# Fused two-layer language-model tower: 128 + 64 feature split in retention, full-block tails in the mixer, other PSUM banks in the second attention

### What does this kernel compute?

```python
# token mixer, one of 4 layers
h = _layernorm(x, g, bt)
uv = h @ Wi.T + bi
u, v = (uv[..., :D], uv[..., D:])
uc = _dwconv_causal(u, cw, cb)
delta = jax.nn.softplus(uc @ wd.T + bd_)
Bm = uc @ wB.T + bB_
Cm = uc @ wC.T + bC_
y = _selective_scan(uc, delta, Bm, Cm)
y = y * jax.nn.sigmoid(v)
return x + (y @ wo.T + bo)

# retention: H = 6 heads, DQK = 128, DV = 64
Q = _xpos((x @ Wq).reshape(B, T, H, DQK), 1.0)
K = _xpos((x @ Wk).reshape(B, T, H, DQK), -1.0)
V = (x @ Wv).reshape(B, T, H, DV)
#   _xpos: concat([x1 * cos_a - x2 * sin_a, x1 * sin_a + x2 * cos_a])
scores = jnp.einsum('bihd,bjhd->bhij', Q, K) * DQK ** (-0.5)
scores = scores * _decay_mask(T)[None]
out = jnp.einsum('bhij,bjhv->bihv', scores, V)
# ... group norm over (DV, T) of each head
return normed * jax.nn.silu(x @ Wg) @ Wo

# second attention: 12 heads of 16
qkv = x @ qkv_w.T + qkv_b
attn = jax.nn.softmax(jnp.einsum('bhnd,bhmd->bhnm', q, k) * scale, axis=-1)
return jnp.einsum('bhnm,bhmd->bhnd', attn, v) @ proj_w.T + proj_b
```

### Which lines change?

In the mixer, `two_projections` makes the u and v (or delta and B) products together: the last 64 output features of both come out of one full 128-column weight block, which leaves them in opposite partition halves for the second product, and the 64-row products stand in three pairs. ACT then reads bank a + 2 in two half-partition pieces instead of one full piece. In retention the features are 128 + 64 as in the mixer, two heads are handled as a pair (first halves of both heads in one block, second halves in another), the two sequences lie in separate banks, and scores are summed over two 64-row products. DVE multiplies 1,024 columns at once by cosine and by sine, and POOL subtracts and adds. The scale and shift of the group norm and the layer norm move from DVE to ACT, and a pair's last products run in the next group's step. In the second attention, values and projection go through bank 2, the group's transposes through banks 6 and 7 at unit 5, and the waits move to just before the next use of those banks. The core of the diff:

```diff
         gnb = rw(P, NCH)
         ra = carve(arena, 0)
-        qk = [[ra(P, N) for _ in range(2)] for _ in range(2)]
-        swp = [ra(P, N) for _ in range(2)]
+        qk = [[ra(P, GB, 2, S) for _ in range(2)] for _ in range(2)]
+        sins = ra(P, GB, 2, S)
         vt = ra(P, GT, HV)
-        gate = ra(P, NCH, N)
-        pm = [ra(P, GB, MW) for _ in range(H0)]
+        gate = [ra(P, NCH, N) for _ in range(2)]
+        pm = [ra(P, GB, 2, MW) for _ in range(2)]
         oT = ra(P, NCH, N)
         ng = ra(P, NCH, N)
...
+            def rotary_sum(g, par, p, w):
+
+                n = 2 * NCH * g + 2 * p + w
+                pool.wait_ge(s_rot, 2 * n + 2)
+                for c, op in ((0, ALU.subtract), (1, ALU.add)):
+                    x = qk[w][(par + p) % 2][:, :, c, :]
...
+            def rotary(g, par, p, w):
+
+                n = 2 * NCH * g + 2 * p + w
+                src = banks[:, 2 * (1 - w):2 * (1 - w) + 2, :].rearrange("p b (c t) -> p (b c) t", c=2)
...
+                for dst, table in ((qk[w][(par + p) % 2], rot_cos[w]), (sins, rot_sin[w])):
+                    dve.tensor_tensor(dst.rearrange("p b c t -> p (b c) t"), src, tab(table), ALU.mult).then_inc(s_rot, 1)
...
+            def apply_mask(g, par, p, b):
+
+                pair = NCH * g + p
+                dve.wait_ge(s_sp, 2 * pair + b + 1)
+                if not isinstance(g, int) or pair >= 2:
+                    dve.wait_ge(s_pv, pair - 1)
+                dve.tensor_tensor(pm[(par + p) % 2][:, b, :, :], banks[:, 6:8, 0:MW], mask[:, 2 * p:2 * p + 2, :],
+                                  ALU.mult).then_inc(s_pm, 1)
...
+            def gated(g, par):
+
+                dve.wait_ge(s_gn, GN_STEPS * (g + 1))
+                dve.wait_ge(s_vge, 7 * g + 3)
+                dve.tensor_tensor(ng, ng, gate[par], ALU.mult).then_inc(s_ng, 1)
...
+            def pieces(a, n):
+
+                lower, upper = slice(0, DV), slice(DV, P)
+                first, second = (lower, upper)[n], (upper, lower)[n]
+                return ((slice(0, P), slice(0, P), slice(0, 2), 0, banks[:, a:a + 2, n * S:(n + 1) * S]),
+                        (lower, first, slice(2, 3), 1, banks[first, a + 2:a + 3, 0:S]),
+                        (upper, second, slice(2, 3), 1, banks[second, a + 2:a + 3, S:2 * S]))
...
-                    for k, blk_ in enumerate(blocks):
-                        act.activation(upad[:, blk_, TAPS - 1:], banks[:, a:a + 3, 0:S][:, blk_, :],
-                                       ACT.Identity, bias=col(j // NG, V_BU + k), scale=1.0).then_inc(s_uve, 1)
+                    for r, rs, blk_, k, src in pieces(a, 0):
+                        act.activation(upad[r, blk_, TAPS - 1:], src, ACT.Identity, bias=col(j // NG, V_BU + k, rs),
+                                       scale=1.0).then_inc(s_uve, 1)
...
+            def two_projections(a, w, x, s_tile, count):
+
+                for n in range(2):
                     for b in range(2):
-                        pe.matmul(banks[:, a + b, n * S:(n + 1) * S], w[:, m * D:m * D + P], x[:, b, :],
+                        pe.matmul(banks[:, a + b, n * S:(n + 1) * S], w[:, n * P:(n + 1) * P], x[:, b, :],
                                   start=n == 0, stop=False)
-                for n, m in enumerate(which):
-                    pe.matmul(banks[:, a + 2, n * S:(n + 1) * S], w[:, block + m * P:block + (m + 1) * P], x[:, 2, :],
-                              start=n == 0, stop=False)
-                for n, m in enumerate(which):
+                for b in range(2):
+                    pe.matmul(banks[:, a + 2, b * S:(b + 1) * S], w[:, (2 + b) * P:(3 + b) * P], x[:, b, :],
+                              start=b == 0, stop=False)
+                places = [[(a + 2, 0, 6), (a, 0, 4), (a, 1, 5)], [(a + 1, 0, 4), (a + 1, 1, 5), (a + 2, 1, 6)]]
+                for n in range(3):
                     for b in range(2):
+                        bank, half, blk_ = places[b][n]
                         r = slice(b * DV, (b + 1) * DV)
-                        pe.matmul(banks[:, a + b, n * S:(n + 1) * S], w[r, tail + m * P:tail + (m + 1) * P], x[r, 2, :],
-                                  start=False, stop=n == len(which) - 1)
-                for n, m in enumerate(which):
-                    for b in range(2):
-                        r = slice(b * DV, (b + 1) * DV)
-                        ins = pe.matmul(banks[r, a + 2, n * S:(n + 1) * S], w[:, m * D + P:(m + 1) * D], x[:, b, :],
-                                        start=False, stop=n == len(which) - 1)
+                        if (n, b) == (2, 1):
+                            pe.wait_ge(s_tile, count)
+                        last = (bank, half) in ((a, 1), (a + 1, 1), (a + 2, 1))
+                        ins = pe.matmul(banks[:, bank, half * S:(half + 1) * S], w[r, blk_ * P:(blk_ + 1) * P], x[r, 2, :],
+                                        start=False, stop=last)
+                        if (n, b) == (0, 0):
+                            ins.then_inc(s_tile, 1)
+                return ins
...
-            def vg(g, n):
-                pe.wait_ge(s_vge, 7 * g + n)
-                if n < GT:
-                    two_halves(banks[:, 4, 0:HV], lambda k: hT[:, k, n * P:(n + 1) * P],
-                               lambda k: wv[:, k, :]).then_inc(s_vgp, 1)
-                else:
-                    c = n - GT
-                    two_halves(banks[:, 4, :], lambda k: wg[:, k, c * P:(c + 1) * P],
-                               lambda k: hT[:, k, :]).then_inc(s_vgp, 1)
-
-            def qk_item(g, h, w):
-                n = 12 * g + 2 * h + w
-                if not isinstance(g, int) or n >= 2:
-                    pe.wait_ge(s_rot, 3 * (n - 1))
-                two_halves(banks[:, 2 + w, :], lambda k: (wq, wk)[w][:, k, h * P:(h + 1) * P],
-                           lambda k: hT[:, k, :]).then_inc(s_qkp, 1)
...
+                wait(pe, s_rot, 2 * (n - 1) if not isinstance(g, int) or n >= 2 else 0)
+                for c in range(2):
+                    m = (2 * p + c) * P
+                    for b in range(GB):
+                        pe.matmul(banks[:, 2 * (1 - w) + b, c * S:(c + 1) * S], (wq, wk)[w][:, 0, m:m + P], hTt[:, b, :],
+                                  start=c == 0, stop=False)
+
+            def qk_tail(p, w):
+                for c in range(2):
+                    m = (2 * p + c) * P
+                    for b in range(GB):
+                        ins = pe.matmul(banks[:, 2 * (1 - w) + b, c * S:(c + 1) * S], (wq, wk)[w][upper(b), 1, m:m + P],
+                                        hTt[upper(b), 2, :], start=False, stop=c == 1)
+                ins.then_inc(s_qkp, 1)
+
...
+                for n, c in enumerate(chunks):
+                    for b in range(GB):
+                        pe.matmul(banks[:, 4 + b, n * S:(n + 1) * S], wg[:, 0, c * P:(c + 1) * P], hTt[:, b, :],
+                                  start=n == 0, stop=False)
+
+            def gate_tail(chunks):
+                for n, c in enumerate(chunks):
+                    for b in range(GB):
+                        ins = pe.matmul(banks[:, 4 + b, n * S:(n + 1) * S], wg[upper(b), 1, c * P:(c + 1) * P],
+                                        hTt[upper(b), 2, :], start=False, stop=n == len(chunks) - 1)
+                ins.then_inc(s_vgp, 1)
...
+            def scores(g, par, p, b):
+
+                pair = NCH * g + p
+                q, k = (qk[w][(par + p) % 2][:, b, :, :] for w in range(2))
+                pe.wait_ge(s_radd, 4 * (pair + 1))
+                wait(pe, s_pm, 2 * pair + b)
+                for lo, hi, at in ((0, S, 0), (P, S, S)):
+                    for c in range(2):
+                        for r in range(2):
+                            ins = pe.matmul(banks[:, 6 + r, at:at + hi - lo], k[upper(r), c, lo:lo + P], q[upper(r), c, lo:hi],
+                                            start=(lo, c) == (0, 0), stop=(lo, c) == (P, 1))
+                ins.then_inc(s_sp, 1)
...
+            def retention_tails(q):
+                pe.wait_ge(s_xn, (q + 1) * GT)
+                for i in range(2):
+                    for b in range(2):
+                        ins = pe.matmul(banks[upper(b), 1, i * P:(i + 1) * P], xn[:, 2 * b + i, P:D], ident[:, :],
+                                        start=i == 0, stop=i == 1)
+                ins.then_inc(s_tr, 1)
+
+            def retention_transposes():
+                for i in range(GT):
+                    ins = pe.transpose(banks[:, 0, i * P:(i + 1) * P], xn[:, i, 0:P], ident[:, :])
+                ins.then_inc(s_tr, 1)
...
+            def ret(g, par, cur, prev):
+                other = 1 - par
+                if prev:
+                    pv(g - 1, other, 1, 5)
                 if cur:
                     pe.wait_ge(s_hT, 2 * (NT + g) + 2)
-                for h in range(H0):
+                    qk_main(g, 0, 0)
+                    if prev:
```

(181 more changed lines are left out.)

334 lines of the change are left out of this document (163 added, 171 removed).

### What does the profiler show before the change?

How to read it: one execution, slowest core, us unless ns; L and a number is a source line. 1 busy time by engine, 2 the same in 40 slices (tenths; PEclk the granted TensorE clock), 3 DMA queues, 4 the chain that set the end, 5 groups by cost and what they waited for, 6 DMA issues and landing times.

```text
span 1906.8 us, 30775 instructions
## 1 busy us (share of the span) xinstructions
PE 1664.4 (87%) x10780; PEld 1097.3 (58%) x10780; DVE 1044.6 (55%) x2412; ACT 621.1 (33%) x1292; POOL 329.9 (17%) x268
## 2 busy tenths in 40 slices
PE   3999999999999999999995787566688888879998
PEld 2777777777775555555554543224455555554766
DVE  3666666666656788888885641112345555544210
ACT  3455555555542111111112431001144444443230
POOL 6311111111112333333331110000100000001110
PEclk9999999999999999999996778887689999988999
DMA  9200000000000000000002009995033000000001
GB/s 251 46 1 29 0 0 28 0 10 19 0 1 17 1 1 0 0 0 0 0 1 100 1 1 391 415 416 214 17 86 111 18 17 22 20 7 3 17 24 26
DMA packets 39031, 110.01 MB, mean 58 GB/s; under 512 B 8467, under 2 KB 17651, under 8 KB 38771
## 3 DMA queue, kind: packets, MB, share of 16 engines
q1 hardware_dynamic: 35123, 104.38, 15.4%
q0 software_dynamic: 1536, 3.15, 0.9%
q10 hardware_dynamic: 2304, 1.57, 0.3%
HBM read 97.99 MB, written 4.72 MB: 54 GB/s over the span
## 4 chain that ended last, share of the span: by engine, by line
PE 59%; issue 26%; POOL 6%; DVE 6%; ACT 2%; SPq 1%; DMA 0%; POOLq 0%; ACTq 0%; DVEq 0%
PE banks L1613 8%; PE banks L1577 8%; PE banks L1578 7%; PE banks L1621 5%; POOL arena L693 5%; PE banks L1626 4%; PE banks L1616 4%; PE banks L2042 3%; PE banks L1931 3%; DVE w_arena L1112 2%; PE banks L1914 2%; PE banks L1586 2%; PE banks L1941 2%; PE banks L1604 2%; PE banks L1591 1%
## 5 line engine op out<-in xcount | busy, mean ns | idle before, releaser
L1577 PE MATMUL banks<-hT,w_arena 96*128 96x512 f32 (+1 forms) x400 | 213.9, 617 | 10.2 <-ACT arena L1364 6.6
L1578 PE MATMUL banks<-hT,w_arena 96*128 96x512 f32 (+1 forms) x400 | 206.1, 597 | 0.0
L693 POOL TENSOR_TENSOR arena<-arena 128x512 f32<-128x512 f32 x96 | 121.9, 1270 | 297.5 <-DVE arena L876 297.5
L1112 DVE TENSOR_REDUCE w_arena<-banks 128x8 f32<-128x2048 f32 x48 | 110.1, 2293 | 90.6 <-PE banks L1914 90.6
L1484 ACT ACTIVATE arena<-banks 128x512 f32<-128x512 f32 x192 | 99.1, 602 | 142.1 <-PE banks L1931 142.1
L429 POOL TENSOR_TENSOR rstd<-vare,mhalf 128x4 f32<-128x4 f32 x64 | 65.3, 1020 | 415.9 <-DVE vare L425 413.2
L876 DVE TENSOR_TENSOR arena<-banks,w_arena 64x512 f32<-64x512 f32 x192 | 132.2, 688 | 6.0
L1578 PEld LDWEIGHTS banks<-hT,w_arena 96*128 96x128 f32 (+1 forms) x400 | 75.1, 188 | 100.5 <-issue 100.5
L680 POOL TENSOR_TENSOR X<-X,w_arena (+1 forms) x32 | 58.2, 1819 | 401.0 <-ACT xn L1341 401.0
L1577 PEld LDWEIGHTS banks<-hT,w_arena 96*128 96x128 f32 (+1 forms) x400 | 68.7, 188 | 85.9 <-issue 41.2
L811 DVE SCALAR_TENSOR_TENSOR arena<-arena,w_arena 128x512 f32<-128x512 f32 x192 | 105.9, 623 | 0.0
(11 more groups left out here) (272 smaller groups left out, 3231.0 us busy)
## 6 DMA issues: line engine op xcount, KB each, us to landing
fc_of_four_slots<-in_fc SPq DMA_DIRECT2D x24, 768.0 KB, 16.1
fc_of_four_slots<-in_fc SPq DMA_DIRECT2D x32, 576.0 KB, 15.4
w_arena<-in_fc SPq DMA_DIRECT2D x24, 768.0 KB, 16.3
w_arena<-in_fc SPq DMA_DIRECT2D x32, 576.0 KB, 15.7
arena<-w_arena SPq DMA_DIRECT2D x192, 32.0 KB, 2.0
w_arena<-in_wzbc SPq DMA_DIRECT2D x4, 672.0 KB, 4.1
fc_of_four_slots<-in_atom_in SPq DMA_DIRECT2D x3, 768.0 KB, 11.5
fc_of_four_slots<-in_atom_out SPq DMA_DIRECT2D x4, 576.0 KB, 13.6
```

What stands on the lines that cost most here:

```text
L693: pool.tensor_tensor(qk[w][h % 2], qk[w][h % 2], swp[w], ALU.add).then_inc(s_radd, 1)
L1112: dve.reduce_max(nmax.rearrange("p m (i r) -> p i m r", i=HQ)[:, :, :, 0], banks[:, 0:HQ, :].rearrange("p i (m n) -> p i m n", m=2), AX_X, ...
L1577: pe.matmul(o, w(0), x(0), start=True, stop=False)
L1578: return pe.matmul(o, w(1), x(1), start=False, stop=True)
```

### How long did it take before?

| quantity | value |
|---|---|
| three runs | 1898.18, 1915.09, 1917.26 us (median 1915.09) |
| profiled execution: time, span | 1908.57 us, 1906.8 us |
| busy over the span: PE, DVE, ACT, POOL | 1664.4, 1044.6, 621.1, 329.9 us |
| mixer, window 200 to 550 us: PE, DVE, ACT busy | 350.0, 228.5, 185.3 us; granted clock 1.00 |
| retention, window 741.2 to 1000 us (258.8 us): PE, DVE, ACT, POOL busy | 249.4, 209.6, 32.6, 88.0 us; granted clock 1.00 |
| second attention, window 1430 to 1690 us (260 us): PE, DVE, ACT busy | 219.7, 145.5, 115.6 us; granted clock 0.99 |

### Did it help?

Faster: a run takes 4.1% less time than it did.

The changed kernel takes 1832.08 us (median of four runs, 1830.83 to 1836.8) where the kernel before took 1911.92 us on the same chip (median of four, the three above and 1908.75): the ratio is 0.9594, with a 95% interval of 0.9551 to 0.9637. The profiled execution took 1831.67 us, with a span of 1829.5 us.

A forecast was written before the change was run, and what follows sets the result against it. TensorE was taken to set the pace in mixer, retention and second attention, so removed matmuls count in full. Sum: 1915 - 30 - 27 - 8 = 1850 us, between 1800 and 1888 in 8 cases of 10.

The forecast's parts named there:

- the three terms: Forecast savings over the whole kernel: mixer 30 us, retention 27 us, second attention 8 us, taken from 1915 us.
- PE sets the pace in all three stages: Mixer, retention, second attention: TensorE sets the pace, so matmuls taken away count in full unless another engine becomes late.
- Mixer, 30 us: Mixer: a step gives back 1.1 us at most, 0.95 taken for overlapping records; 30 us over 32 steps.
- the rival in which they reach PE: Mixer: added ACT pieces reach PE, +0.5 us a step, +16 us; slower by over 1% overall given 0.04.
- Second attention, 8 us: Second attention: waits for values and hT, 3.7 + 3.2 us in four groups, mostly go; 8 us in eight groups.
- Retention, 27 us: Retention: fewer matmul columns save net 3.8 us a group, 30 us in all, less 3 us for a longer drain.
- The wait for the rotated keys: Retention: POOL's sums put about 5 us between product and scores, which may stall PE 1 to 2 us a group.
- The drain, 3 us: Retention: a longer drain costs 3 us, taken off the 30 us gain.
- The way to slower: Mixer ACT pieces +16 us, retention stalls of 6 us a group +18 net, attention -8: 1941 us; over 1% slower 0.04.

### Why was the prediction right in direction and range, and which terms of its sum were mis-sized?

**The main cause.** The kernel is 77 us of span faster (1906.8 to 1829.5) for three separate reasons: the mixer lost matmul work on a PE that never idled in the steady steps (32 us), the second attention lost waits of PE with its work unchanged (28 us), and retention lost matmul work, part of which was given back in waits, in a lower clock and in a longer drain (the emptying of the pipeline behind the last group; 16 us). Each part put alone on the kernel before made it faster: the mixer's to 0.985, attention's to 0.9825, retention's to 0.9858 of its time. These are 29, 33 and 27 us, 89 together against 78 for the whole change, each uncertain by some 8 us; the shares above are read from the traces. The forecast was 1850 us (1800 to 1888) and the time is 1832 us: direction and range held, and the three terms, 30 us for the mixer, 27 for retention and 8 for attention, met 32, 16 and 28. That the sum came within 18 us is in part luck, as the 11 us that retention fell short stood against the 20 us that attention gave beyond its term.

**PE sets the pace in all three stages: right for the work, not for the waits.** In the mixer PE is busy for all 15.80 us of a step, as it was for all 16.97, and in retention for 45.34 of 48.38. In the second attention it was idle for 25.5 of 170.9 us before, and those waits were what the change took away.

**Mixer, 30 us for one pair less in each of two double projections: the mechanism was right, and the total close in part by luck.** In the chain four pairs took 2.07 us and three take 1.50 us, 1.14 us a step. The forecast had 0.95, lowered for overlap between records; the chain, which has no overlap in it, would have given the figure itself. It took this for all 32 steps; 29 steady steps gave 33.8 us, and the passage from the last steps to retention gave 2 us back. The five more ACT pieces a step cost nothing: ACT went from 9.04 to 11.98 us of a step and PE never waited for it, so the rival in which they reach PE is out.

**Second attention, 8 us: the step that was mis-sized, by 20 us.** The forecast counted of PE's idle time ahead of the shifted scores only what named a releaser, 6.9 us in four groups (values and transposes), and let some of it come back. Beside it stood 8.5 us whose releaser read "issue". The chain shows what it was: gaps of 0.82 us directly behind each projection and 0.69 us behind the second values, as long as the named ones, ahead of the same instruction. They were waits for the evacuation of the same banks.

With only the waits for values and projection put back into the changed kernel, a group of attention took 42.3 us instead of 38.2 and the kernel 1863 us instead of 1832; the gaps of 0.81 and 0.70 us were there again. Part of that is the clock: the two groups of that run at a granted clock of 1.00 took 40.5 and 40.6 us, and the same two 38.6 and 38.3 without the waits. By themselves the waits cost about 2.2 us, half of the 4.2 us by which a middle group got shorter at full clock (42.3 to 38.1 us). Of the rest, 0.8 us a group was the wait for the transposed inputs of the projections, gone since the transposes moved; no run separates what remains. With attention's part alone, PE's idle time ahead of the shifted scores fell from 17.2 to 3.2 us in four groups and the kernel from 1916.0 to 1882.7 us. Little came back elsewhere: the waits for the evacuated q and k rose by 1.6 us in four groups (0.8 us in two groups before, 3.2 us in four after), and the wait for the maxima fell from 6.7 to 3.5 us. The stage's end lost 3.9 us and its opening gained 7.3, which the forecast had neither of.

**Retention, 27 us: the mechanism was right, the size was off by 11 us.** The forecast had 46 us of PE work in a group and 1 to 2 us of waits behind rotation and sums, 47.9 us; six groups took 48.8 us each on average. That closeness hides two errors that cancel. The work was cheaper than forecast: with the second pair's product moved ahead of the output projection, a group has 43.46 us of PE at full clock, in part because short pairs cost less than was taken from the mixer's (0.44 us for 256 columns in place of 0.57 to 0.60): one call of scores, four pairs of 64-row products of 256, 256, 128 and 128 columns, takes 1.31 us in the chain. And the wait cost more than its length: the 1.8 us for the gated values is followed by an output projection of 5.8 us (4.1 to 7.1 over the groups) at a granted clock of 0.63 to 0.77, that is, PE ran part of it at 1.2 instead of 2.4 GHz. Moving that one product took the wait to 0.3 us and the projection to 4.1 us, retention from 418.7 to 396.7 us, and the kernel to 1813 us, 19 us less by the medians and 27 by the ratios; the forecast had only the 1 to 2 us a group of the wait itself. The wait for the rotated keys, which the forecast named, is there but small, 0.7 us a group. The Trainium skill's page "TensorE: Matmul & The Clock Gate" says, under "What's actually happening", that the array is throttled by default and activity releases it; the trace agrees as far as the direction goes, with 0.63 behind the wait and 1.00 without it.

**The drain, 3 us: too small.** The last group, from its first q and k product to the experts' first transposes, takes 83.1 us instead of 72.6, as its second pair's products with the values and the whole of its third pair now run in a step with nothing else to fill it: scores, mask, scores, mask, products, then the statistics. Of the 10.5 us, 1.1 lie in the last output projection (7.17 us instead of 6.06) and 1.9 in the gap ahead of the experts (9.1 instead of 7.2 us), whose cause the trace doesn't show. The first group gains 9.2 us from the same shift (42.6 instead of 51.8), and the six between gain 17.4. That gives the 16 us.

**The way to slower.** The forecast's strongest way to a slower kernel wanted ACT's added pieces to hold up PE in the mixer and stalls of 6 us a group in retention. PE waits for no ACT piece in a steady step of the mixer, and its waits in retention come to 3.0 us in 48.4.

### What carries over to other kernels?

Idle time with the releaser "issue" isn't free of cause: look in the chain at what stands directly ahead of the gap, and where an evacuation of the same kind stands there, count it with the named waits. When PE's work is shortened in a stage, look for the one place where PE now waits longest and put an independent product ahead of it; here 1.45 us of work moved by one place took 11.6 us of waits out of seven groups and 12.2 us of slow matmuls behind them. Prices of matmuls are better taken from the chain than from the mean of a record, and in a short loop of eight groups the first and last deserve a term of their own.

### What did the hardware show that was not expected?

**A short wait can lower PE's clock.** In retention PE was idle for 1.8 of 2.3 us; the granted clock was 0.63 in the next 2.5 us and 0.77 in the 3.3 us behind them. With the wait cut to 0.3 to 0.7 us the whole projection ran at 1.00 in all seven groups. In attention with the waits put back, a gap of 1.1 us was followed by 3.7 us at 0.55. The fall doesn't come each time and isn't the same each time. Behind waits of 1.74 us the output projection took 4.14, 7.06 and 5.82 us in three groups of one execution:

```profile
692.58 4.14 PE L1832 MATMUL banks<-w_arena,arena 128*128 128x192 f32 x24 [1.74 <-DVE arena L924]
...
739.82 7.06 PE L1832 MATMUL banks<-w_arena,arena 128*128 128x192 f32 x24 [1.74 <-DVE arena L924]
```

The kernel before has gaps of 0.8 us throughout its attention. In the four groups from 1461 to 1632 us none was followed by a fall; just ahead of them, behind one of 0.84 us, the clock was 0.59:

```profile
1440.00:1444.00 4.00, 4.00 (x20) 1.42 (x13) 2.11 (x1) 1.40 (x4) 0.41 (x1) 0.59 0.38 91
```

**DVE and POOL slow each other in retention.** POOL's two sums behind one item take 2.49 us; where DVE's product with the gate runs beside them they take 4.01 us, and the product takes 2.14 us:

```profile
880.35 2.49 POOL L686 TENSOR_TENSOR arena<-arena 128x512 f32<-128x512 f32 x2 [2.17 <-DVE arena L867]
885.45 4.01 POOL L686 TENSOR_TENSOR arena<-arena 128x512 f32<-128x512 f32 x2 [2.60 <-DVE arena L867]
886.19 2.14 DVE L924 TENSOR_TENSOR arena<-arena 128x1536 f32<-128x1536 f32 x1
```

The product takes 2.13 to 2.19 us in the seven groups with the sums beside it and 1.76 us in the eighth, which has none; in the kernel before it took 1.76 us in all eight. A DVE product of 6 elements took 1.19 us beside a POOL sum and 0.17 without one. The Trainium skill's "GPSIMD Engine Reference", under "Specifications", says that POOL shares its SBUF interfaces with DVE and that DVE instructions with two SBUF inputs contend for them. The trace agrees: the slowed ones have both inputs in SBUF, while a mask product, with one input in PSUM, took its usual 0.95 us beside the same two sums. In retention this lies on the chain to the output projection.
